# Second attention pass of a four-layer graph network: of eight weighted rows GpSimd makes six and ScalarE two

## What was changed

GpSimd makes six rows of a half instead of seven; ScalarE makes the last two, head by head, with sixteen instructions per half instead of eight. The thresholds of the semaphores follow. Nothing else is changed.

```diff
@@ -1769,6 +1769,7 @@
                     W = peak[:, 2 * HALF * P:2 * HALF * (P + HEADS * D)].rearrange("p (h t f) -> p h t f", h=2, t=HALF)
                     staged = sb(inner, "staged", [P, P])
                     alpha = sb(inner, "alpha", [P, 2, P // 2])
+                    POOLED = HALF - 2
                     acc = ps(inner, "acc3", [P, 4, 512])
                     al_ps = ps(inner, "al_ps", [P, 512])
 
@@ -1788,7 +1789,7 @@
                                 pool.wait_ge(s["al_ready"], 2 * j + (h + 1))
                                 pool.wait_ge(s["part_ready"], 16 * j + (8 * h + 8))
                                 for u in range(0, HALF, STRIPS):
-                                    for v in range(u, min(u + STRIPS, HALF - 1)):
+                                    for v in range(u, min(u + STRIPS, POOLED)):
                                         at = 2 * HEADS * (v % STRIPS) + HEADS * (v // STRIPS)
                                         pool.tensor_tensor(
                                             W[:, h, v, :].rearrange("p (k f) -> p k f", f=D),
@@ -1809,32 +1810,32 @@
                             for h in range(2):
                                 act.wait_ge(s["al_turned"], j + 2)
 
-                                act.wait_ge(s["w_ready"], 14 * j + (7 * h + 7))
-                                act.wait_ge(s["w_act"], 2 * j + (h + 1))
+                                act.wait_ge(s["w_ready"], 2 * POOLED * j + (POOLED * h + POOLED))
+                                act.wait_ge(s["w_act"], 4 * j + (2 * h + 2))
                                 act.activation(alpha[:, h, :].rearrange("p (q x) -> p q x", q=STRIPS),
                                                al_ps[:, 0:P].rearrange("p (q h x) -> p h q x", q=STRIPS, h=2)[:, h],
                                                ACT.Copy).then_inc(s["al_ready"], 1)
 
-                        def last_row(j, h):
+                        def last_rows(j, h):
                             act.wait_ge(s["al_ready"], 2 * j + (h + 1))
                             act.wait_ge(loaded2[h], 16 * j + 16)
                             act.wait_ge(s["part_ready"], 16 * j + (8 * h + 8))
-                            u = HALF - 1
-                            at = 2 * HEADS * (u % STRIPS) + HEADS * (u // STRIPS)
-                            for k in range(HEADS):
-                                done = act.activation(W[:, h, u, D * k:D * k + D], xs[:, h, D * u:D * u + D], ACT.Copy,
-                                                      scale=alpha[:, h, at + k:at + k + 1])
-                            done.then_inc(s["w_act"], 1)
+                            for u in range(POOLED, HALF):
+                                at = 2 * HEADS * (u % STRIPS) + HEADS * (u // STRIPS)
+                                for k in range(HEADS):
+                                    done = act.activation(W[:, h, u, D * k:D * k + D], xs[:, h, D * u:D * u + D], ACT.Copy,
+                                                          scale=alpha[:, h, at + k:at + k + 1])
+                                done.then_inc(s["w_act"], 1)
 
                         act.activation(staged[:, :], logits[:, 0:P], ACT.Exp).then_inc(s["al_staged"], 1)
                         with act.Fori(0, TPC - 1) as j:
                             hand_over(j)
                             stage(j + 1)
                             for h in range(2):
-                                last_row(j, h)
+                                last_rows(j, h)
                         hand_over(TPC - 1)
                         for h in range(2):
-                            last_row(TPC - 1, h)
+                            last_rows(TPC - 1, h)
 
                     @block.tensor
                     def _(pe):
@@ -1849,10 +1850,10 @@
                                 pe.wait_ge(s["hot_ready"], 2 * j + (h + 1))
                                 for u in range(HALF):
                                     tile = j * CHUNKS + (h * HALF + u)
-                                    if u < HALF - 1:
-                                        pe.wait_ge(s["w_ready"], 14 * j + (7 * h + u + 15))
+                                    if u < POOLED:
+                                        pe.wait_ge(s["w_ready"], 2 * POOLED * j + (POOLED * h + u + 1 + 2 * POOLED))
                                     else:
-                                        pe.wait_ge(s["w_act"], 2 * j + (h + 3))
+                                        pe.wait_ge(s["w_act"], 4 * j + (2 * h + u - POOLED + 5))
                                     pe.wait_ge(s["part_added"], tile + 5)
                                     for k in range(2):
                                         last = pe.matmul(acc[:, u % 4, P * k:P * k + P], W[:, h, u, P * k:P * k + P],
@@ -1869,8 +1870,8 @@
                     @block.vector
                     def _(dve):
                         dve.sem_inc(s["part_added"], 8)
-                        dve.sem_inc(s["w_ready"], 14)
-                        dve.sem_inc(s["w_act"], 2)
+                        dve.sem_inc(s["w_ready"], 2 * POOLED)
+                        dve.sem_inc(s["w_act"], 4)
 
                         def add(j, h, u, base):
                             tile = j * CHUNKS + (h * HALF + u)
```

## What the kernel has to compute

```python
def _gatv2(x, src, dst, Wl, Wr, att, bias):
    xl = (x @ Wl).reshape(-1, H, C)
    xr = (x @ Wr).reshape(-1, H, C)
    e = leaky_relu(xl[src] + xr[dst], 0.2)
    logits = einsum('ehc,hc->eh', e, att)
    m = segment_max(logits, dst)
    p = exp(logits - m[dst])
    alpha = p / segment_sum(p, dst)[dst]
    out = segment_sum(alpha[:, :, None] * xl[src], dst)
    return out.mean(axis=1) + bias
x = _bn(leaky_relu(_gatv2(x, src, dst, Wl1, Wr1, att1, b1), 0.01) + x, g1, be1)   # three times
```

## Baseline

| what | value |
|---|---|
| median of three executions | 10390.65 us (10385.63 to 10395.07) |
| the profiled execution's own time | 10403.44 us |
| its span | 10401.6 us |
| mean granted TensorE clock over the span | 0.777 of full speed |
| busy over the span: TensorE, VectorE, ScalarE, GpSimd | 7562.5, 6687.9, 2779.6, 6975.4 us |
| busy in 6320 to 6910 us of the span, the first round's second pass and what follows it: TensorE, VectorE, ScalarE, GpSimd | 485.29, 440.70, 211.58, 512.14 us |
| granted clock in that stretch | 0.93 |

### Its profile

One profiled execution on the slowest core, in us unless ns is written; L12 is line 12 of the kernel. 1 busy time (PEld: TensorE's weight loads), 2 busy tenths in 40 slices (PEclk: granted clock), 3 DMA queues, 4 the chain that ended last, 5 costly groups with the idle time before them and its releaser, 6 DMA issues. The chain is left out here.

```text
span 10401.6 us, 219166 instructions
## 1 busy us (share of the span) xinstructions
PE 7562.5 (73%) x59621; PEld 5576.5 (54%) x59621; DVE 6687.9 (64%) x15137; ACT 2779.6 (27%) x9073; POOL 6975.4 (67%) x7472
## 2 busy tenths in 40 slices
PE   6888887998999956899555556865553885555487
PEld 6888874665333334666433335753332774333377
DVE  8999986776999967677433338833335882333686
ACT  0122210102666610000022223422222441222242
POOL 1777775775666610577477777957775995777596
PEclk9555558998656568899777778977776996777798
DMA  1111112112333310111133330013332002333100
GB/s 11 11 12 12 11 11 60 28 28 43 77 76 77 77 61 0 24 29 28 40 89 88 89 81 19 26 50 88 88 86 57 26 25 66 90 88 88 38 26 21
DMA packets 892213, 506.08 MB, mean 49 GB/s; under 512 B 601959, under 2 KB 837537, under 8 KB 891136
## 3 DMA queue, kind: packets, MB, share of 16 engines
q1 hardware_dynamic: 714658, 421.91, 14.9%
q0 software_dynamic: 170336, 83.53, 6.0%
q10 hardware_dynamic: 7166, 0.08, 0.2%
HBM read 437.13 MB, written 66.85 MB: 48 GB/s over the span
## 5 line engine op out<-in xcount | busy, mean ns | idle before, releaser
L1500 POOL DMA_INDIRECT xs<-node_table,idx x2448 | 2376.3, 971 | 1076.7 <-issue 777.7
L1162 POOL DMA_INDIRECT xs<-node_table,idx x1224 | 1237.3, 1011 | 1022.4 <-ACT idx L1172 616.7
L1562 DVE SCALAR_TENSOR_TENSOR act_z<-z,act_z 128x1024 f32<-128x1024 f32 x612 | 721.0, 1220 | 1738.8 <-ACT act_z L1528 1738.8
L1607 PE MATMUL xt<-ident,xs 128*32 128x128 f32 x4896 | 539.2, 390 | 1556.8 <-DMA xs<-node_table,idx 1349.0
L1793 POOL TENSOR_TENSOR peak<-alpha,xs_again 128x256 f32<-128x256 f32 x2142 | 1520.9, 745 | 221.5 <-ACT alpha L1814 215.1
L1858 PE MATMUL acc<-peak 128*128 128x128 f32 x9792 | 1314.1, 287 | 219.9 <-DVE sums L1880 186.9
L1607 PEld LDWEIGHTS xt<-ident,xs 128*32 128x32 f32 x4896 | 418.5, 155 | 1803.3 <-issue 1602.1
L1858 PEld LDWEIGHTS acc<-peak 128*128 128x128 f32 x9792 | 1198.6, 192 | 331.2 <-DVE sums L1880 297.4
L530 POOL DMA_INDIRECT records_by_destination<-recd_in,row_in x800 | 975.7, 1220 | 346.0 <-issue 228.9
L977 POOL DMA_INDIRECT messages_by_source<-m_msgs,m_rows x816 | 795.6, 975 | 426.5 <-issue 246.4
L1880 DVE TENSOR_TENSOR sums<-sums,acc 128x256 f32 x2448 | 880.1, 414 | 251.6 <-PE acc L1858 248.7
(11 more groups left out here) (267 smaller groups left out, 13046.9 us busy)
## 6 DMA issues: line engine op xcount, KB each, us to landing
locb<-loc_rows SPq DMA_DIRECT2D x306, 512.0 KB
xs<-node_table,idx POOLq DMA_INDIRECT x3672
m_locb<-loc_rows SPq DMA_DIRECT2D x102, 512.0 KB
xwin<-node_table SPq DMA_DIRECT2D x2448, 16.0 KB
gathered<-xs SPq DMA_DIRECT2D x306, 128.0 KB
xs_again<-gathered SPq DMA_DIRECT2D x306, 128.0 KB, 2.1
srcb<-src_rows SPq DMA_DIRECT2D x408, 64.0 KB, 2.8
c_sent_in<-messages_by_source SPq DMA_DIRECT2D x4, 3366.0 KB, 22.1
```

Of the source, the lines that this page charges most:

```text
L1162: pool.indirect_dma_start(out=xs[:, h, D * u:D * u + D], out_offset=None, in_=htab, in_offset=bass.IndirectOffsetOnAxis(ap=idx[:, h, u:u + ...
L1500: pool.indirect_dma_start(out=xs[:, h, D * u:D * u + D], out_offset=None, in_=htab, in_offset=bass.IndirectOffsetOnAxis(ap=idx[:, h, u:u + ...
L1562: last = dve.scalar_tensor_tensor(act_z[:, k, :, :], z[:, k, :, :], 0.2, act_z[:, k, :, :], ALU.mult, ALU.add)
L1607: pe.matmul(xt[2 * D * q:2 * D * q + D, h, cols], xs[:, h, D * v:D * v + D], ident[:, :], start=True, stop=True)
```

## Timing with the edit

New time over old: 0.9964, so close to no change.

| kernel | median us (lowest to highest) | ratio to before, 95% interval |
|---|---|---|
| before | 10390.23 (10385.63 to 10395.07) | |
| after | 10353.89 (10344.65 to 10356.11) | 0.9964 (0.9951 to 0.9976) |

The change wins 36 us where 151 us were forecast. Over 153 turns that is 0.24 us a turn.

What follows compares the result with a forecast made beforehand. GpSimd was taken to bound the second pass at 9.94 us a turn; relieved to 8.7 us, with imperfect meshing a turn of 8.95 us, 0.99 us less times 153 turns, 151 us off 10390.65 us: 10240 us, range 10195 to 10315 us.

Steps and rivals of the forecast that it cites:

- engines that do not mesh: Second pass: four resources at 8 to 8.7 us, coupled by four PSUM buffers and two halves, put at 8.95 us a turn.
- VectorE's term: Second pass: VectorE's half, from three additions to the end of five, takes 4.34 us, so at most 8.7 us a turn.
- GpSimd's relief: Second pass: 12 multiplications instead of 14 at 0.612 us, plus 1.37 us, make 8.7 us a turn, from 9.94 us.
- Its loss to VectorE: GpSimd's second pass: 1.37 us of each turn goes to slowed multiplications, taken as the same after the change.
- The overlap of ScalarE's instructions: Second pass: eight ScalarE instructions take 1.79 us in a run, so four rows take 7.2 us, about 8 us a turn.
- the feared 10480 us: ScalarE becomes the limit: 32 unoverlapped instructions of 0.306 us make a turn 10.5 us; 0.05 for slower by over 0.2%.
- The ring of reload, six rows and three tiles: One half's buffer: reload 2.1 us, six rows at 0.71 us, then three tiles on TensorE, about 8.0 us; it fits.
- The forecast's way to a shorter turn: Second pass: GpSimd bounds, so relieving it shortens the turn by 0.99 us, times 153 turns 151 us.
- all of its cases: Forecast times: 10240 us; 10200 us if only the 8.7 us limit held; some 10308 us if a turn took 9.4 us.
- the same 8.5 to 8.7 us of three engines: Turn limits after the change: GpSimd 8.7 us, VectorE at most 8.7 us, TensorE's 16 tiles at most 8.5 us.

## Looking back

### Why the forecast of 10240 us missed the measured 10354 us

The change moved one row of each half from GpSimd to ScalarE, was forecast to save 151 us and saved 36 us (10390.2 to 10353.9 us).

**The main cause: VectorE was full as well, and stayed the limit.** It is occupied for the whole turn of the loop, 10.0 us before and 9.8 us after, by sixteen additions, two one-hot instructions and two loads of eight window starts into its registers, 0.6 us each, with 0.30 us between a load's end and the next addition. With those loads left out of the changed kernel it took 10242.9 us. That this is nearly the forecast is partly luck, as the forecast's 0.25 us a turn for engines that do not mesh was a guess. The same edit on the kernel before gave 10399.2 us, where 10395.5 us was the kernel before on that chip, because there GpSimd with seven rows held the turn as well. Both engines had to be relieved. With four loads of four starts in place of two of eight, and nothing left out, the changed kernel took 10258.8 us: the two gaps fell from 0.96 and 0.57 us to 0.71 and 0.33 us, which is 75 us over 153 turns, and the one-hot instruction became shorter, which is 33 us.

**The step that failed** was VectorE's term: its half was taken as 4.34 us, from the first addition to the last, and a turn so as "at most 8.7 us". That left out the gaps in front, 0.57 us in the half read and 0.96 us in the other, because the row named TensorE as the one waited for. With them the sum is 4.34 + 0.57 us and, in the other half, 4.12 + 0.96 us (6611.47 to 6615.59 us in the trace before): 10.0 us, the whole turn. The trace before could have told: TensorE began the half's tiles at 6604.88 us and needs 0.71 us for the first, so it was done 0.6 us before the addition at 6606.17 us that was said to wait for it, and VectorE's queue has a load of 0.598 us that ended at 6605.87 us, 0.30 us before that addition.

**What held.** GpSimd's relief was sized rightly: forecast 8.7 us a turn, measured 1318.5 us / 153 = 8.6 us. Its loss to VectorE, taken as unchanged at 1.37 us a turn, was 1.3 us. The overlap of ScalarE's instructions was read rightly: sixteen take 3.50 us (forecast 3.6), and with its second row left out again the kernel took 10354.5 us, so it costs nothing; the feared 10480 us did not come. The ring of reload, six rows and three tiles, put at 8.0 us, did not bind: with GpSimd making four rows instead of six the kernel took 10353.4 us. The forecast's way to a shorter turn, from GpSimd's 9.94 us to 8.7 us, was open for GpSimd but not for the loop. The range of 10195 to 10315 us missed because all of its cases started from the same 8.5 to 8.7 us of three engines.

**Where the 36 us come from.** They did not come by the forecast's way, a turn that follows GpSimd, but by a side effect. GpSimd with seven rows was hardly ever idle, so VectorE's one-hot instruction met a multiplication in progress in 301 of 306 cases and took 1.512 us on average; with six rows it met one in 153 of 306, and it takes 1.387 us. Two a turn make 0.25 us, times 153 are 38 us. With no multiplications at all each took 1.218 us and the kernel 10296.1 us, 55 us less than the 10351.1 us that a kernel with the same VectorE instructions as the changed one took on that chip; 2 x 0.169 us x 153 would be 52 us. With four rows instead of six nothing was gained, since the one-hot instruction stayed at a mean of 1.391 us: in that trace GpSimd's first row of a half still begins just ahead of one of the two (6614.80 against 6614.89 us), and 149 of 306 met a multiplication in progress. That is a reading and was not tested by itself. The Trainium skill, "SBUF — State Buffer", section "Who interferes with whom", says that a VectorE instruction with two SBUF inputs contends with a GpSimd instruction that reads SBUF, that the port pair they share is locked for one of them and not divided, and that the order of issue decides who blocks. The traces agree: the one-hot instruction that began 0.02 us ahead of a multiplication took 1.22 us and the multiplication 1.67 us; where the multiplication began 0.08 us ahead the one-hot instruction took 1.61 us.

**What stays open.** With the loads made short a turn is 9.1 us (6606.66 to 6615.74 us) and not 8.7; TensorE was busy for 367.3 of 400 us there (6350 to 6750 us) and VectorE still has gaps of 0.71 and 0.33 us. Which of the two holds the last 0.4 us was not tried. The gap of 0.96 us is 0.06 us before the load, 0.597 us of load and 0.30 us behind it, and with a load of 1.098 us in its place it was 1.46 us, so 0.36 us of it do not go by the load's length. What those 0.36 us are was not separated; with no load at all 0.46 us of gap were left there, which may be another wait. Open too are why the one-hot instruction is shorter with four loads, and what slows the eight additions that run without a gap when one load of sixteen starts serves both halves (10381.4 us).

### What to carry to other kernels

Before an engine is relieved, sum up every engine's whole turn from one event to the same event of the next turn, gaps included, and take a gap off only once its releaser is shown to have ended just then; a gap that grows and shrinks with a load on the engine's own queue, as here from 0.71 to 0.96 and 1.46 us, is the engine's own. The profile does not count loads of registers as busy, and here they sat in such gaps. Where two engines are full, relieving one brings only what the other happens to give (36 us here, and nothing the other way round), and the two changes must be timed together (156 us).

### What the runs showed of the hardware

- A load of registers from SBUF on VectorE's queue took 345, 597 and 1100 ns for 4, 8 and 16 values. The Trainium skill, "DMA: Bandwidth & Descriptors", section "Latency and other measured facts", puts the floor of a `tensor_load` at about 600 ns; here 4 values took 345 ns, so the measurement decides.
- The load runs on the queue while an issued instruction still executes: 306 of 612 loads of four values lay wholly within a one-hot instruction and left no hole, while the load of 597 ns at the loop's end began 0.06 us after the last addition of the turn had ended. Before the change and after it, the next addition began 0.30 us after the load's end behind 297 of 306 loads. Four loads of four values a turn were 95 us faster than two of eight, 33 us of it by a shorter one-hot instruction.
- What GpSimd loses to VectorE's two one-hot instructions hardly depends on how many rows it makes. Its busy time a turn less 0.612 us for each multiplication is 9.94 - 8.57 = 1.4 us with 14 of them, 8.62 - 7.34 = 1.3 us with 12, and with 8 of them (310.2 us for 393, so 6.3 us a turn, less 4.9 us) 1.4 us. The mean of one therefore rises as rows are taken away, from 745 to 818 ns, though nothing got slower.
